# Loading the sampled pixels of a deformable convolution as shared half strips in a ring of four

**Trace summary.** How to read it: one execution, slowest core, us unless ns; L and a number is a source line. 1 busy time by engine, 2 the same in 40 slices (tenths; PEclk the granted TensorE clock), 3 DMA queues, 4 the chain that set the end, 5 groups by cost and what they waited for, 6 DMA issues and landing times. The chain is left out here.

```text
span 4235.3 us, 92558 instructions
## 1 busy us (share of the span) xinstructions
PE 3893.6 (92%) x32471; PEld 2584.2 (61%) x32471; DVE 2584.4 (61%) x8765; ACT 1774.3 (42%) x4557; POOL 1595.6 (38%) x2857
## 2 busy tenths in 40 slices
PE   4999999999999998999987999999999999986457
PEld 3666666666666666666654555666666666665245
DVE  2444344444444443444326888999999999977534
ACT  3555545555555554555421111333333333346124
POOL 3445444545445443545412222233223323345210
PEclk8999999999999999999998999999999999999755
DMA  5666666666666666666635666777777777754869
GB/s 127 128 127 121 128 111 129 126 123 125 121 127 127 130 118 113 127 129 121 110 71 215 247 232 255 268 259 255 268 263 256 264 267 256 255 173 127 336 253 394
DMA packets 766082, 781.42 MB, mean 185 GB/s; under 512 B 77472, under 2 KB 648608, under 8 KB 749232
## 3 DMA queue, kind: packets, MB, share of 16 engines
q1 hardware_dynamic: 660144, 701.54, 60.2%
q10 hardware_dynamic: 104448, 71.85, 5.7%
q0 software_dynamic: 1024, 2.10, 0.1%
HBM read 594.60 MB, written 179.54 MB: 183 GB/s over the span
## 5 line engine op out<-in xcount | busy, mean ns | idle before, releaser
L350 PE MATMUL a_ob<-a_sr,wcv 128*128 128x512 f32 (+3 forms) x2820 | 1085.3, 519 | 0.8 <-DVE a_xo L480 0.8
L427 ACT COPY a_sr<-a_sb 128x576 f32<-128x576 f32 (+7 forms) x1296 | 621.0, 562 | 977.9 <-PE a_sb L335 970.1
L335 PEld LDWEIGHTS a_sb<-a_tt,a_win 32*128 32x128 f32 x19008 | 662.6, 187 | 315.5 <-issue 208.1
L335 PE MATMUL a_sb<-a_tt,a_win 32*128 32x144 f32 x19008 | 755.9, 302 | 67.7 <-DMA a_win<-xtp 56.0
L505 POOL TENSOR_TENSOR a_sx<-a_hh 128x576 f32<-128x576 f32 x260 | 378.9, 1457 | 930.6 <-DVE a_hh L457 922.5
L350 PEld LDWEIGHTS a_ob<-a_sr,wcv 128*128 128x128 f32 x2820 | 493.6, 192 | 280.4 <-issue 232.1
L457 DVE TENSOR_SCALAR a_hh<-a_hh 128x576 f32<-128x576 f32 (+1 forms) x128 | 59.5, 465 | 947.4 <-ACT a_hh L406 947.4
L1061 DVE TENSOR_TENSOR b_P<-b_P,b_x 128x1024 f32<-128x1024 f32 x512 | 620.4, 1213 | 0.1
L971 PE MATMUL b_z<-b_P,b_ew 128*128 128x512 f32 x1024 | 476.7, 608 | 0.0
L1192 POOL TENSOR_TENSOR b_ss<-b_st 128x12 f32<-128x12 f32 (+2 forms) x167 | 35.2, 211 | 1134.4 <-DVE b_pp L1136 994.0
L974 PE MATMUL b_z<-b_P,b_ew 128*128 128x512 f32 x1024 | 460.3, 592 | 0.0
(11 more groups left out here) (181 smaller groups left out, 5435.0 us busy)
## 6 DMA issues: line engine op xcount, KB each, us to landing
b_P<-pd SPq DMA_DIRECT2D x128, 2048.0 KB, 7.4
a_win<-xtp SPq DMA_DIRECT2D x4192, 36.0 KB
a_xin<-in_x SPq DMA_DIRECT2D x128, 256.0 KB, 5.6
xtp<-a_tn ACTq DMA_DIRECT2D x128, 256.0 KB, 4.9
x1d<-a_xo SPq DMA_DIRECT2D x128, 256.0 KB, 5.2
b_x<-x1d SPq DMA_DIRECT2D x128, 256.0 KB, 7.7
x2d<-b_xa SPq DMA_DIRECT2D x128, 256.0 KB, 2.8
d_wb<-in_w SPq DMA_DIRECT2D x16, 2048.0 KB, 18.7
```

The source lines that it names most:

```text
L335: t = e.matmul(d[:, 0:3 * m_, :, NU_ * i:NU_ * i + NU_], win[32 * q:32 * q + 32, Q % NWB, NWIN // 3 * h + i, j, :], m, start=(j == 0), sto ...
L350: t = e.matmul(ob[:, r:r + m, :], k["wcv"][:, 3 * (2 - kr) + kx, :], rows[:, :, t_, :], start=(t_ == 0 and r == 0), stop=(t_ == 8))
L427: a = e.copy(bass.AP(d.tensor, d.offset, [list(d.ap[0]), [1152, ni], [1536, nk], [32, 4], [1, m]]), bass.AP(v.tensor, v.offset, [list(v.ap ...
```

**Starting point.**

| | before |
|---|---|
| median of 3 executions | 4228.92 us (4227.3 to 4242.59) |
| the profiled execution | 4237.15 us, its span 4235.3 us |
| PE busy, whole span | 3893.6 us (92%) |
| DVE / ACT / POOL busy | 2584.4 / 1774.3 / 1595.6 us |
| DMA issues of `a_win<-xtp` | 4192, of 36 KB each |
| moved by DMA, whole span | 781.42 MB |

**Task.**

```python
offset = _offset_conv(x, w_off)                       # 18 offsets per pixel
off = offset.reshape(B, K * K, 2, Ho, Wo)
dy, dx = (off[:, :, 0], off[:, :, 1])
py = base_y.astype(x.dtype)[None] + dy                # base: the pixel plus the tap
px = base_x.astype(x.dtype)[None] + dx
sampled = _bilinear_gather(x, py, px)                 # four corners, zero outside
return jnp.einsum('bckhw,ock->bohw', sampled, w_conv.reshape(O, C, K * K))
...
x = x + _L0_conv_ref(_ln_c(x), L0_conv_w_off, L0_conv_w_conv)
```

**Change tried.** Each window was two halves of four pixel rows, and quads that follow one another share four of their eight rows. After the change the ring holds four half strips of four rows each, every one loaded once (16 DMAs; an image has 34 halves), and quad q of an image reads halves q and q + 1. Which of the two is `j` = 0 depends on the parity. The rows of a half are aligned so that a quad's eight rows are exactly two halves, so the constant `cy` and its index shift by one. A half is issued ahead of the first quad Q for which the half four before it was last used by a quad before Q. TensorE waits for two semaphores in place of one.

```diff
+NHALF = GI + 2
-NST, NTP, NWB, NSR = 2, 3, 2, 12
+NST, NTP, NWH, NSR = 2, 3, 4, 12
...
+def half_of(Q, j):
+
+    b, q = divmod(Q, GI + 1)
+    return b * NHALF + q + (q + j) % 2
+
+
+def half_rows(h):
+
+    return range(4 * (h % NHALF) - 3, min(4 * (h % NHALF) + 1, H + 3))
+
+
+def last_quad(h):
+
+    b, i = divmod(h, NHALF)
+    return b * (GI + 1) + min(i, GI)
...
             Q, h = samples[slot]
-            while h == 0 and windows < min(Q + NWB, NQUAD):
+            while h == 0 and windows < B * NHALF and (windows < NWH or last_quad(windows - NWH) < Q):
                 out.append(("window", windows))
                 windows += 1
...
-    win = S("a_win", [128, NWB, NWIN, 2, 128])
+    win = S("a_win", [128, NWH, NWIN, 128])
...
-                w.wait_ge(win_in[Q % NWB], win_count[Q])
+                for j in range(2):
+                    w.wait_ge(win_in[half_of(Q, j) % NWH], win_count[half_of(Q, j)])
...
-                                         win[32 * q:32 * q + 32, Q % NWB, NWIN // 3 * h + i, j, :], m,
+                                         win[32 * q:32 * q + 32, half_of(Q, j) % NWH, NWIN // 3 * h + i, :], m,
                                          start=(j == 0), stop=(j == 1))
...
-                    y = (centre(first)[1] + 8) % 8
+                    y = (centre(first)[1] + 3) % 8
...
             elif o[0] == "window":
-                Q = o[1]
-                n, m_ = quad(Q)
-                b, c = centre(n)
-                last = b * GI + min(GI - 1, (c + m_ + 1) // 4)
-                for g in range(max(b * GI, last - 2), last + 1):
-                    w.wait_ge(tn_out[g % NTN], 16 * (g // NTN + 1))
-                w.wait_ge(sampled, 3 * (Q - NWB) + 3)
-                for y in win_rows[Q]:
-                    i = (y + 8) % 8
+                h = o[1]
+                b, i = divmod(h, NHALF)
+                for g in range(max(0, i - 1), min(i, GI - 1) + 1):
+                    w.wait_ge(tn_out[(b * GI + g) % NTN], 16 * ((b * GI + g) // NTN + 1))
+                if h >= NWH:
+                    w.wait_ge(sampled, 3 * last_quad(h - NWH) + 3)
+                for y in half_rows(h):
                     for q in range(4):
                         src = bass.AP(xtp.tensor, (b * PIX + (y + 3) * PC + 32 * q) * 128,
                                       [[128, NI], [NU_ * 128, NWIN], [1, 128]])
-                        d = 32 * q + NI * (i % 4)
-                        e.dma_start(win[d:d + NI, Q % NWB, :, i // 4, :], src).then_inc(win_in[Q % NWB], 16)
+                        d = 32 * q + NI * ((y + 3) % 4)
+                        e.dma_start(win[d:d + NI, h % NWH, :, :], src).then_inc(win_in[h % NWH], 16)
...
-    a = 5 - (m + 1) % 4
+    a = 5 - (m + 2) % 4
```

More of the change, by code:

```diff
@@ L270, in phase_a @@
     x1_out = [sem(f"x1_out{i}") for i in range(2)]
-    win_in = [sem(f"win_in{i}") for i in range(NWB)]
+    win_in = [sem(f"win_in{i}") for i in range(NWH)]
     order = order_a()
[L275 to L281, removed]
+    win_count, total = {}, [0] * NWH
+    for h in range(B * NHALF):
+        total[h % NWH] += 16 * 4 * len(half_rows(h))
+        win_count[h] = total[h % NWH]
     z_count, total = {}, 0
```

**Forecast.** The prediction took TensorE as the first phase's limit, with a_win waits caused by SyncE's load issues. 50 us of waits and about 16 us of clock gave 4228.9 - 66 = 4163 us, range 4142 to 4190.

**Outcome.** The edit saved 1.7% of the run time.

The kernel took 4165.36 us (median of 4 executions, 4159.85 to 4168.03) against 4235.76 us before on the same chip (4227.3 to 4254.81): a ratio of 0.9829, 95% interval 0.9805 to 0.9854. That is 1.7% faster, by more than the noise. The forecast was 4163 us. The profiled execution after took 4168.03 us with a span of 4166.2 us, 69.1 us shorter than before's.

What follows compares the result with a forecast made beforehand.

Steps and rivals of the forecast that it cites:

- The place of the gain: First phase, about 2,220 of 4,235 us: TensorE is the limit, and 50 of 56.0 us of a_win waits go.
- the size of the loads: Window loads in the first phase: halved traffic, 154 to 79 MB, is worth little, since nothing else waits for DMA there.
- The cost of a stall in clock: Sampling matmuls behind stalls run at a lower granted clock; a dozen long stalls at 1.3 us give back about 16 us.
- The seams: Three seams between images: about 1.5 us of window wait left at each, taken off as 56.0 - 6 = 50 us.
- The slower side: SyncE, waiting for normalised rows, delays x loads; TensorE waits about 1 us in each of 128 steps: 4355 us, chance 0.02.

**Why the prediction was right in its number and wrong in one step.**

**The place of the gain was right.** The prediction looked for the gain in the first phase, where the matmuls are the limit and the window loads were what they waited for. PE's waits for the window fell from 56.0 us to 1.4 us; the forecast counted 50 us.

**The main cause.** The window now arrives before it is needed: 54.6 us fewer waits for it make up most of the 69.1 us. In the kernel before, a quad's window (32 loads of the pixel rows from which a quad of four image rows is sampled) can be loaded only when the quad two before it has been sampled, because the ring holds two windows. In an ordinary step the window is needed 19.7 us later. At a seam between two images a quad of only two rows lies in between, and the load has under 10 us. These are the issues and the first use at the first seam (start us, us, engine line op):

```profile
578.68 11.21 SPq L588 DMA_DIRECT2D a_win<-xtp  x32
...
598.42 3.26 PE L335 MATMUL a_sb<-a_tt,a_win 32*128 32x144 f32 x48 [8.46 <-DMA a_win<-xtp]
```

At the three seams 19.7, 16.0 and 20.2 us passed from the first issue to the first use: 11.2 to 11.9 us of issues, then 8.5, 4.1 and 9.1 us until the data was there. So PE waited 8.5, 6.3 and 8.8 us at the seams, and 0.2 to 3.5 us in 26 ordinary steps in which the load came late too (for the longest of them 24.2 us passed from the first issue to the use). The change halves the data and gives up to a second step of lead. Either is enough inside the images: with half strips, each loaded once, but a ring of three and so the old lead, the kernel kept no wait there, and with whole windows and a ring of three it took 4177.83 us, against 4249.26 us for the kernel before on that chip, and the only wait left was that for the very first window. At the seams the longer ring is what takes the waits away: half strips in a ring of three left three waits of about 11 us, 33.2 us in all, and the kernel took 4204.33 us.

**The step that failed: the size of the loads, put at nothing.** The prediction explained the waits by the 11.5 to 11.9 us in which SyncE issues 32 loads. It took the time behind the last issue as some 4 us, and held the halved traffic, 154 to 79 MB, to be worth little, since nothing else waits for DMA. But the windows' own loads wait for it. With the same 32 issues, the same ring of two and half the data, the kernel took 4184.03 us, 1.6% less than before, and the waits fell to 10.4 us, although the issues at the seams still took 11.1 to 11.7 us. What shrank is the time behind the last issue, to 2.1, 2.2 and 2.4 us. The 4 us of the prediction came from the mildest of the three seams. Nor does the number of issues decide: with 16 issues and 17 pixel groups per load in place of 9, the time rose to 4383.93 us, 3.6% above the kernel before on its chip, and 53 waits of 162.6 us stood in the trace; the same kernel with 9 groups took 4204.33 us, 1.2% below the kernel before, and had three. The median issue there took 576 ns with 68 KB, and 307 ns with 36 KB. So the issue time is a large part of a load, but only a part, and beyond some size it grows with the data. What halved issues would be worth with the data kept is not shown by any run. That the number came out is in part luck: the change halves issues and data together and lengthens the lead, so either reading forecasts that the waits go.

**The cost of a stall in clock: right in sum, wrong in its parts.** The prediction added 16 us for matmuls that run at a lower granted clock behind a stall, a dozen stalls at 1.3 us. PE's busy time fell by 16.5 us at the same number of instructions, but only 12.2 us of that (2064.8 to 2052.6 us) lie between the first and the last sampling, and about 4 us lie in the later phases, which the change doesn't touch. The price of a long stall was right: behind the five longest waits for the window (8.84, 8.46, 6.34, 6.26 and 3.51 us) the sampling took 3.15 to 3.27 us in place of 1.88 us. There were five of them, not a dozen, so they account for about 7 us; the rest was not taken apart. Nor is the stall the whole reason. The clock had fallen ahead of it at the first and third seam, where the last sampling of the short quad took 2.85 us in place of 1.57 us, and with whole windows in a ring of three, where no wait for the window is left at the seams, the first sampling behind each still took 3.26 us. After the change only the first seam shows this. At the second seam the granted clock was 0.69 in the stall and 0.70 in the 5 us behind it, between the 1.2 and the 2.4 GHz level, and it is 1.00 there after. The Trainium skill, "TensorE: Matmul & The Clock Gate", Part 1, says that the default state is throttled and that activity releases the throttle; by that rule a stall costs more than its own length, and the trace agrees, with 3.15 us against 1.88 us for the sampling behind the stall.

**The seams: milder than allowed.** The prediction set aside 1.5 us of remaining wait at each of the three seams, and took 6 us off for it where three times 1.5 us are 4.5 us. At the first two seams PE waits 0.96 and 0.95 us, and for ScalarE, not for the window. One wait of 1.4 us for the window is left, at the third seam.

**The start was not foreseen.** The first sampling starts 8.6 us earlier (61.1 against 69.7 us), because the first half strip's loads go out without the second group of normalised rows. When the first half strip had to wait for that group, the first sampling began at 67.9 us. It is not shown that this is worth anything at the end: that kernel's profiled span was 4165.1 us, against 4166.2 us with the early start, since the changed kernel ran at a mean granted clock of 0.83 around the first seam (560 to 600 us) and the other at 1.00, which took the lead back. In the changed kernel no long wait stood ahead of that fall, only waits of 0.92 and 0.37 us for ScalarE in the short quad. The other kernel has the same two waits there without the fall, so why it came is open.

**The slower side did not come.** The prediction feared that SyncE, held up by normalised rows of a later group, would delay the loads of x behind it in the same queue. SyncE does wait for the stores of normalised rows of a later group, 107.7 us in all in the sampling stage against 0.9 us before, ahead of x loads in its queue. But PE waited for x only for the very first rows, 29.9 us against 31.6 us before, so those waits fall into slack of SyncE's queue.

**What to carry to other kernels.**

When an engine waits for loads that its queue issues one by one, time the whole of it, from what frees the buffer to the first use, and set that against the time that the schedule leaves for it; the issue time is only one part, and the size of the transfers sets the rest. Before reworking what is loaded, try one more buffer: here that alone took the kernel from 4249.26 to 4177.83 us. Look for the shortest step of the schedule, such as a seam between images, because a lead counted in steps is shortest there.

**What the runs showed of the hardware.**

- An issue of these loads takes SyncE 307 ns in the median whether a load holds 18 or 36 KB, but 576 ns with 68 KB. The longest took 1284, 2017 and 2992 ns. So a long stretch of issues in a trace can be an effect of the transfers and not their cause.
- A load whose outer dimension is 8 partitions seems to run on 8 of the 16 DMA engines. The pages of the profiles count 77,472 packets under 512 B before and 61,088 after: 16,384 fewer for 2,048 fewer loads, eight each; with four partitions per load and all 4192 loads they count 60,705, four fewer each.

```profile
DMA packets 766082, 781.42 MB, mean 185 GB/s; under 512 B 77472, under 2 KB 648608, under 8 KB 749232
```
```profile
DMA packets 602226, 705.73 MB, mean 169 GB/s; under 512 B 61088, under 2 KB 484768, under 8 KB 585392
```
```profile
DMA packets 598403, 704.09 MB, mean 168 GB/s; under 512 B 60705, under 2 KB 480929, under 8 KB 581553
```

  The Trainium skill, "DMA: Bandwidth & Descriptors", Rules for kernel authors, states that an outermost dimension of size c under 16 confines a DMA to at most c engines. The counts agree if each engine adds one small packet, but they would be the same with one for each partition; what a load over all 16 engines would take was not tried.
- The Trainium skill, "DMA: Bandwidth & Descriptors", Issuing engines are not separate DMA queues, calls the sequencer's time to initiate a DMA usually small relative to the DMA. For one load the traces agree: 307 ns, against 4.1 to 9.1 us from the last issue to the use at the seams before. But the issues follow one another, and 32 of them held the queue for 11.5 us of a 16 us step.
